# Self- and cross-attention run six sequences apart in one pipeline instead of one after the other

**Profiler page.** The page is one execution under the profiler, slowest core; times in us unless marked ns, Lnnn a source line. Parts: engine busy times, 40 slices in busy tenths (PEclk is TensorE's granted clock), DMA queues, the critical chain, the costliest instruction groups (busy, mean ns, idle before and its releaser), DMA issues. The chain is left out here.

```text
span 730.6 us, 18365 instructions
## 1 busy us (share of the span) xinstructions
PE 668.4 (91%) x6839; PEld 511.6 (70%) x6839; DVE 379.7 (52%) x814; ACT 287.1 (39%) x646; POOL 326.4 (45%) x421
## 2 busy tenths in 40 slices
PE   4799999876899999999875899899999999999997
PEld 4677777545787878787752588667777777777885
DVE  3566654436466666665417899643222222222678
ACT  1455555431244444444533622133433333333321
POOL 2357644343112121211004532567777777776332
PEclk9999999989699999999976999999999999999999
DMA  7000000001121111111006891133333333332871
GB/s 211 14 14 10 10 10 14 14 16 26 21 35 29 34 29 33 30 33 25 11 2 205 220 253 33 32 93 102 106 104 101 102 107 103 102 102 88 286 254 43
DMA packets 49556, 55.85 MB, mean 76 GB/s; under 512 B 8462, under 2 KB 43776, under 8 KB 49472
## 3 DMA queue, kind: packets, MB, share of 16 engines
q1 hardware_dynamic: 39124, 33.16, 17.0%
q0 software_dynamic: 7584, 20.72, 8.9%
q10 hardware_dynamic: 2764, 0.80, 0.5%
HBM read 34.34 MB, written 14.55 MB: 67 GB/s over the span
## 5 line engine op out<-in xcount | busy, mean ns | idle before, releaser
L1555 PE MATMUL s<-wx,routed_out 128*128 x316 | 109.4, 469 | 0.3 <-issue 0.3
L1405 DVE TENSOR_TENSOR routed_out<-s,routed_out 128x176 f32<-128x176 f32 x79 | 27.0, 342 | 142.3 <-ACT routed_out L1252 142.1
L736 ACT ACTIVATE b_pt<-s 128x1024 f32<-128x1024 f32 x64 | 63.5, 1020 | 76.4 <-PE s L788 76.4
L1193 POOL DMA_INDIRECT slot_rows<-stage,dest x79 | 78.1, 989 | 28.9 <-issue 19.8
L1166 POOL DMA_INDIRECT routed_in<-normed_rows,token x79 | 77.2, 977 | 24.0 <-issue 20.6
L1574 PE MATMUL last<-wx,routed_out 88*128 x316 | 81.5, 380 | 0.6 <-DVE routed_out L1410 0.6
L718 DVE TENSOR_REDUCE b_mx<-s 128x8 f32<-128x1024 f32 x32 | 39.2, 1224 | 70.8 <-PE s L833 70.8
L1555 PEld LDWEIGHTS s<-wx,routed_out 128*128 128x128 f32 x316 | 54.8, 193 | 18.2 <-issue 1.7
L1174 POOL TENSOR_TENSOR h_full<-h_full,silu_gate 128x512 f32<-128x512 f32 (+1 forms) x24 | 34.8, 1450 | 69.4 <-ACT h_full L1233 69.4
L1574 PEld LDWEIGHTS last<-wx,routed_out 88*128 88x128 f32 x316 | 53.6, 190 | 5.6 <-issue 1.4
L1258 ACT COPY stage<-last 128x256 f32<-128x256 f32 x79 | 29.4, 372 | 61.5 <-PE last L1574 61.5
(11 more groups left out here) (271 smaller groups left out, 1387.7 us busy)
## 6 DMA issues: line engine op xcount, KB each, us to landing
wx<-slot_rows SPq DMA_DIRECT2D x16, 512.0 KB, 8.8
b_qk<-b_rot SPq DMA_DIRECT2D x128, 32.0 KB
wx<-in_w_gate SPq DMA_DIRECT2D x4, 528.0 KB
wx<-in_w_up SPq DMA_DIRECT2D x4, 528.0 KB
wx<-in_w_down SPq DMA_DIRECT2D x4, 528.0 KB
x_sb<-in_x SPq DMA_DIRECT2D x4, 512.0 KB, 6.4
normed_rows<-stage SPq DMA_DIRECT2D x4, 512.0 KB, 3.6
out<-x_sb SPq DMA_DIRECT2D x16, 128.0 KB, 3.5
```

The source lines that it names most:

```text
L736: nc.scalar.activation(pt[:, c % 2, u].rearrange("p h q -> p (h q)"), s2[:, u].rearrange("p a n -> p (a n)"), ACT.Exp, scale=HD_B ** -0.5) ...
L1193: nc.gpsimd.indirect_dma_start(out=slot_rows[:, :], out_offset=bass.IndirectOffsetOnAxis(ap=dest[:, n:n + 1].bitcast(U32), axis=0), in_=ys ...
L1555: last = nc.tensor.matmul(s2[:, n % 2, 0, 0:2 * FE], xT[:, n % 2, P * k:P * k + P], wx[:, bass.ds(e, 1), 2 * FE * k:2 * FE * k + 2 * FE].r ...
```

**Timings so far.**

- time, median of 3 runs: 738.05 us (737.42 to 744.85)
- profiled execution: time, span of its profile: 732.41 us, 730.6 us
- TensorE busy, share of the span: 91%
- VectorE, ScalarE, GpSimd busy: 52%, 39%, 45%
- TensorE in 95 to 105 us (self-attention): 10.00 of 10 us, granted clock 1.00
- TensorE in 225 to 235 us (cross-attention): 9.72 of 10 us, granted clock 1.00
- mean granted TensorE clock of the execution: 0.958

**Computes.**

```python
x = x + self_attention(layernorm(x))    # 16 query heads of 16, one shared k/v head, causal softmax, output projection
x = x + cross_attention(layernorm(x), ctx, pos)   # 32 heads of 8; q and k turned by tables of cos and sin of pos (rotary), softmax, output projection
x = x + experts(layernorm(x))           # 16 experts, 4 per token, and a shared one
```

**Change tried.** Cross-attention runs in the same steps as self-attention, `LAG = 6` sequences behind: step `t` holds self step `t` and then the cross halves `2(t-6)-1` and `2(t-6)`. Every engine goes through the three units in that order. Since both now use the same PSUM banks in turn, each unit's matmuls wait for what the other pipeline's earlier units still read. Four parts are taken out of their units and put elsewhere: the cross projection (in two halves) and the rotary multiplications stand in the self unit, the first half of the projection in steps 9 to 13 at the end of the even cross unit before it; self-attention's projection and its copies by ScalarE stand in the middle of the odd cross unit; and on SyncE's queue the transfers of the rows of maxima are issued ahead of those that stack heads. The tables of cos and sin are built in another order, both for four sequences at a time. GpSimd's memsets of cross-attention's buffers are moved.

```diff
-BEHIND = 19
+LAG = 6
...
+    def crossed(c):
+        return 2 * (c - 1 - LAG)
+    def table(n):
+        return 1 - n % 2, n // 2
+    def split(c):
+        return 9 <= c <= NB - 3
...
 # self_attention, sync
             sp.dma_start(qa[HD_A:P:32, b % SL], mT[:, b % 2, :]).then_inc(mrow_in[b % 2], 16)
+
+    def sync_stack(sp, c):
         b = c + 4
...
 # self_attention, vector, behind x_added
+        g["cross"]["rotary"](dve, c - LAG + 2)
...
 # self_attention, tensor: shifted
-            need(pe, g["cross"]["xcT_done"], crossed(b))
+            cross = g["cross"]
+            need(pe, cross["max_done"], 2 * cross["halves"](crossed(b) + 3) - 1)
+            need(pe, cross["exp_done"], 2 * cross["halves"](crossed(b)))
+            need(pe, cross["v_out"], cross["upto"](crossed(b) + 2))
+            need(pe, cross["xcT_done"], cross["upto"](crossed(b) + 6))
+            need(pe, cross["oT_done"], cross["upto"](crossed(b) - 4))
 # turn_max
+            need(pe, g["cross"]["max_done"], 2 * g["cross"]["halves"](crossed(b - 1) + 3))
 # values
+            need(pe, g["cross"]["o_normed"], g["cross"]["upto"](crossed(b + 1) - 2))
...
         scores(c + 2, c)
+        other = c - LAG + 2
+        if not split(c):
+            g["cross"]["project"](pe, other, 0, (upto(c + 3), tabled(c), g["cross"]["upto"](crossed(c) - 4)))
...
             last.then_inc(out_done, 1)
+        g["cross"]["project"](pe, other, 1, (upto(c + 3), tabled(c), g["cross"]["upto"](crossed(c) - 4)))
+
+    def project(pe, c):
         b = c + 4
...
-            need(pe, tab_out, min(c, 8))
+            need(pe, tab_out, tabled(c))
+            need(pe, g["cross"]["sin_done"], g["cross"]["upto"](crossed(c) + 6))
+            need(pe, g["cross"]["x_added"], g["cross"]["upto"](crossed(c) - 4))
...
 # cross_attention
+    def beside(c):
+        return (c + 1) // 2 + LAG
...
+    def project(pe, b, part, clear):
+        if not 0 <= b < NB:
+            return
+        qkv, tabs, added = clear
+        pe.wait_ge(xcT_done, b + 1)
+        need(pe, x_added, added)
+        need(pe, before["qkv_out"], qkv)
+        need(pe, before["tab_out"], tabs)
...
 # cross_attention, tensor: shifted
-            if h == 0:
-                pe.wait_ge(before["x_added"], NB)
+            own = beside(h)
+            need(pe, before["max_done"], 2 * before["upto"](own + 2) - 1)
+            need(pe, before["exp_done"], 2 * before["upto"](own))
+            need(pe, before["xnT_done"], before["upto"](own + 5))
+            need(pe, before["oT_done"], before["upto"](own - 2))
+            need(pe, before["x_added"], before["upto"](own - 2))
 # values
             if u == 0:
+                need(pe, before["o_normed"], before["upto"](beside(h + 1) - 1))
                 need(pe, o_normed, b)
...
         shifted(c)
-        turn_max(turned(c))
+        turn_max(turned(c), c)
+        middle(pe)
         values(c - 1)
         scores(c + 3, c)
...
 # attention
+    def halves(t):
+        return [c for c in (2 * (t - LAG) - 1, 2 * (t - LAG)) if b["steps"][0] <= c <= b["steps"][1]]
...
+    def split_step(eng, n, rest, t):
+        def middle(c):
+            return (lambda e: own[rest](e, t)) if self_in(t) and c % 2 else (lambda e: None)
+        if self_in(t):
+            own[n](eng, t)
+            if not any(c % 2 for c in halves(t)):
+                own[rest](eng, t)
+        for c in halves(t):
+            other[n](eng, c, middle(c))
```

More of the change, by code:

```diff
@@ L318, in self_attention @@
     FIRST, LAST = -7, NB + 1
-    g["self"] = {"init": init, "mx": mx, "v": v, "exp_done": exp_done, "x_added": x_added, "xnT_done": xnT_done, "qkv_out": qkv_out,
-                 "max_done": max_done, "mT_out": mT_out, "o_normed": o_normed, "steps": (FIRST, LAST)}
     def there(b):
@@ L326, in upto, with tabled @@
     def upto(b):
-        return min(b, NB - 1) + 1
-    def crossed(t):
-        return (t - 1 - BEHIND + 7) // 2 + 1
+        return max(min(b, NB - 1) + 1, 0)
+    def crossed(c):
+        return 2 * (c - 1 - LAG)
     def tables(c):
         return (c - 1,) if 1 <= c <= 8 else ()
+    def table(n):
+        return 1 - n % 2, n // 2
+    def tabled(c):
+        return max(min(c, 8), 0)
+    def split(c):
+        return 9 <= c <= NB - 3
+    g["self"] = {"init": init, "mx": mx, "v": v, "exp_done": exp_done, "x_added": x_added, "xnT_done": xnT_done, "qkv_out": qkv_out,
+                 "max_done": max_done, "mT_out": mT_out, "o_normed": o_normed, "oT_done": oT_done, "tab_out": tab_out,
+                 "upto": upto, "tabled": tabled, "split": split, "steps": (FIRST, LAST)}
     def first_bank(i):
@@ L416, in vector @@
             for strip in range(4):
-                src = trig[:, n // 4, 4 * (n % 4):4 * (n % 4) + 4, :].unsqueeze(3).broadcast_to([P, 4, 4, 8])
+                part, four = table(n)
+                src = trig[:, part, 4 * four:4 * four + 4, :].unsqueeze(3).broadcast_to([P, 4, 4, 8])
                 nc.vector.tensor_copy(wide[:, n % 2, :, 32 * strip:32 * strip + 32].rearrange("p b (f x) -> p b f x", x=8), src).then_inc(widened, 1)
@@ L442, in scalar @@
             act.wait_ge(tab_done, n + 1)
-            nc.scalar.copy(rope[:, n // 4, 4 * (n % 4):4 * (n % 4) + 4, :].rearrange("p b t -> p (b t)"), mid).then_inc(tab_out, 1)
+            part, four = table(n)
+            nc.scalar.copy(rope[:, part, 4 * four:4 * four + 4, :].rearrange("p b t -> p (b t)"), mid).then_inc(tab_out, 1)
         b = c - 2
@@ L452, in scalar, with scalar_qkv @@
             nc.scalar.copy(xnT[:, b % 2].rearrange("p k t -> p (k t)"), s2[:, 1, 0, 0:D]).then_inc(xnT_done, 1)
+    def scalar_qkv(act, c):
         b = c + 4
@@ L541, in tensor @@
                 pe.wait_ge(exp_done, 2 * c + 2)
+            need(pe, g["cross"]["exp_done"], 2 * g["cross"]["halves"](crossed(c)))
+            need(pe, g["cross"]["oT_done"], g["cross"]["upto"](crossed(c) - 4))
             for k in range(KC):
@@ L581, in tensor @@
             last.then_inc(proj_done, 1)
-    return sync, gpsimd, vector, scalar, tensor
+    return {"sync": sync, "sync_stack": sync_stack, "gpsimd": gpsimd, "vector": vector, "scalar": scalar, "scalar_qkv": scalar_qkv,
+            "tensor": tensor, "project": project}
 def cross_attention(nc, io, g, before, tmp):
@@ L620, in cross_attention @@
     ctx_in = [sem(f"ctx_in{i}") for i in range(2)]
-    (zeroed, init, ln_stats, ln_aggr, eps_done, rstd_done, xn_done, trx_done, xcT_done, proj_done, cos_done, sin_done, rot_done,
+    (zeroed, init, v_init, ln_stats, ln_aggr, eps_done, rstd_done, xn_done, trx_done, xcT_done, proj_done, cos_done, sin_done, rot_done,
      ob_added, vp_done, v_out, s1_done, max_done, mT_done, mT_out, s2_done, exp_done, pv_done, sums_out, tb_done, rc_done,
      o_normed, trO_done, oT_done, out_done, x_added) = (sem("b_s_" + n) for n in (
-        "zeroed", "init", "ln_stats", "ln_aggr", "eps_done", "rstd_done", "xn_done", "trx_done", "xcT_done", "proj_done", "cos_done",
+        "zeroed", "init", "v_init", "ln_stats", "ln_aggr", "eps_done", "rstd_done", "xn_done", "trx_done", "xcT_done", "proj_done", "cos_done",
         "sin_done", "rot_done", "ob_added", "vp_done", "v_out", "s1_done", "max_done", "mT_done", "mT_out", "s2_done", "exp_done",
@@ L629, in cross_attention, with halves, upto @@
     STACK = 16 * 8
-    g["cross"] = {"init": init, "zeroed": zeroed, "mx": mx, "qk": qk, "v": v, "xcT_done": xcT_done, "steps": (FIRST, LAST)}
     def half(h):
         return 0 <= h < NH
+    def halves(h):
+        return max(min(h, NH - 1) + 1, 0)
+    def upto(n):
+        return max(min(n // 2, NB - 1) + 1, 0)
+    def beside(c):
+        return (c + 1) // 2 + LAG
+    g["cross"] = {"init": init, "zeroed": zeroed, "v_init": v_init, "mx": mx, "qk": qk, "v": v, "max_done": max_done, "exp_done": exp_done,
+                  "v_out": v_out, "xcT_done": xcT_done, "oT_done": oT_done, "o_normed": o_normed, "sin_done": sin_done, "x_added": x_added,
+                  "halves": halves, "upto": upto, "steps": (FIRST, LAST)}
     def batch(n):
@@ L658, in sync, with sync_rows @@
             sp.dma_start(qk[HD_B:P:32, b % SL, :, 0, :], mT[:, b % 2, :]).then_inc(mrow_in[b % 2], 16)
+    def sync_rows(sp, c):
         b = batch(c + 5)
@@ L661, in sync @@
             need(sp, s2_done, 2 * (b - SL) + 2)
+            if b < SL:
+                sp.wait_ge(init, b + 1)
             for part in range(2):
@@ L685, in gpsimd, with rotary @@
             nc.gpsimd.tensor_tensor(x[:, b, :], x[:, b, :], g["ob"][:, 1, :], ALU.add).then_inc(ob_added, 1)
+    def rotary(dve, b):
+        if not 0 <= b < NB:
+            return
+        dve.wait_ge(proj_done, b + 1)
+        need(dve, rot_done, 2 * b)
+        dve.wait_ge(before["tab_out"], 2 * (b // 4) + 2)
+        for table, dst, done in ((1, by_cos, cos_done), (0, by_sin, sin_done)):
+            nc.vector.tensor_tensor(dst[:].rearrange("p a w t -> p (a w) t"), mid[:].rearrange("p (a t) -> p a t", a=4),
```

(96 more changed lines are left out.)

**Forecast.** It took the tensor engine to bound attention, with time to win only in the handover: 738 - 24 (handover loss) + 6 (preamble) + 1 (new bank waits) = 721 us, 8 times in 10 between 707 and 737.

**Effect.** The edit cost 2.8% of the run time.

The changed kernel takes 762.15 us (median of 4 runs, 754.16 to 764.80), the kernel before 738.62 us beside it (737.42 to 744.85): 1.0283 times as long, 95% interval 1.0187 to 1.0379. The forecast was 721 us.

The account below looks back on a forecast made before the run.

Parts of the forecast that it names:

- 17 of the 24 won and 7 left: Handover, 135 to 195 us: some 24 of 60 us lost; 6 us for the preamble and 1 us for waits stay.
- TensorE bounds attention: Through attention: tensor engine busy 96 to 100% at full clock while either kind runs alone; vector and scalar engines have slack.
- only at its seams: Only time with TensorE idle or slow can be won; it lies in the handover, 135 to 195 us.
- The step that failed: Handover spread under about ten mixed steps, other sequences' work between dependent parts; it ceases to be a stage.
- the 15 us of idle time that were to be won: Handover, 135 to 195 us: TensorE idle for 15 us over six stretches, part of the 24 us lost.
- The 6 us put down for cross-attention's preamble: Steps 3 to 5: no cross scores yet to cover the wait on the normalised sequence; 6 us stay.
- 1 us for new waits on shared banks: New waits on banks shared by both halves: 1 us in all, since projections fill the gaps.
- The 9 us of lost clock: Handover, 135 to 195 us: 45 busy us at granted clocks of 0.50 to 0.83 are worth about 36.
- the end of attention stays as it is: The drain at the end of attention: claimed unchanged by the lag of six, with no term in the sum.
- The rival that was named: Ten mixed steps stall 2.5 us each on shared PSUM banks: 25 us outweigh 18 won, 745 us; chance of slower 0.12.

Follow-up runs that it names:

- the same filled kernel: The changed kernel with 52 unread matmuls in front of waits in steps 3 to 7: 756.47 us (744.66 to 768.07), 1.0267 times the kernel before.

**Why the prediction was wrong.**

The main cause: the lag of six did not remove the pauses of the handover from self- to cross-attention (135 to 195 us in the kernel before). It cut them into shorter ones and spread them over the first six steps that hold parts of both (3 to 8, 62 to 182 us), and the granted clock was low there for longer. These steps idle for 16.0 us where the handover idled for 15.0, and their 104 busy us at a granted clock of 0.83 are worth about 86, so by this reckoning 18 us go to the clock for 9 in the handover: 34 us lost in place of 24, where the forecast had 17 of the 24 won and 7 left. That the pauses carry a price beyond themselves is shown by filling them: with 78 unread matmuls in the pauses of these steps and of the end of attention the kernel took 743.9 us in place of 762.15 us, 18 us less with more work. With the overlap alone undone, by a lag of 16 sequences, it took 748.5 us, so 13.6 us of the loss go with the lag and some 8 us with the other parts of the change.

That is not the whole loss. Between the two traces attention is 29 us longer, 23 us of TensorE busy longer with the same matmuls and 6 us of idle time. Of these 29 us, 10 are the 34 for 24 of the steps just named and 7 are more idle time behind them (13.9 for 7.2 us), 6 lie in the end of attention and 4 ahead of step 3; the rest is spread. How much of the loss is the low clock and how much the new waits isn't settled: at the same mean granted clock (0.940 and 0.939) the changed kernel still took 12.7 us more (754.2 for 741.5 us), and undoing the overlap took 9.5 us of idle time and 3.5 us of busy time out of the trace.

- That TensorE bounds attention held. At full clock a step with one self unit and two cross halves takes 20.3 us, its parts apart took 7.63 + 12.09 = 19.7 us. So there was nothing to win in the middle of the pipeline, only at its seams, as forecast.
- The step that failed is the one that said that every unit would have work from another sequence between its dependent parts, so that the handover would cease to be a stage. It holds from step 9 on: 182 to 315 us run at 1.00 and idle for 7.9 us of 133. In steps 3 to 8 it doesn't. There cross-attention has its projections and rotary turns, but no or few scores, values and outputs yet. Self-attention's projection waits three times for the rotary multiplications to leave the bank they share (4.2 us), the cross scores wait for row maxima (4.6 us), and the normalised sequences, their copies and those of the values add 4.6 us. So of the 15 us of idle time that were to be won none was.
- The 6 us put down for cross-attention's preamble in steps 3 to 5, with 1 us for new waits on shared banks, were terms of the right kind at less than half their size: 7 us for 16.0. Only the waits seen before were carried over, and not those that the new order makes: the projection's wait for the rotary multiplications is one on a bank that both kinds of attention now share, and alone takes 4.2 us.
- The 9 us of lost clock were counted as won with the idle time. The lost clock doubled instead, to 18 us. From 155 to 165 us TensorE had work for the whole stretch, busy for 10.00 of 10 us, at a granted clock of 0.50.
- That the end of attention stays as it is did not hold in the traces: from the transposed scores of cross half 28 on it took 36.3 us (379.2 to 415.5 us) for 30.1 us (356.2 to 386.3 us), at 0.51 for 0.74 over its last part. With lag 16 the end was slow too (34 us at 0.54), so the lag of six isn't needed for it. What makes the clock fall there, and when, is open.
- From step 9 to cross half 27 TensorE idles for 7 us more than behind the handover in the kernel before, where the forecast had at most its 1 us for new waits. Waiting for shared banks is the smaller part: self-attention's values waited for cross-attention's normalised output twice, 2.2 us in all. The larger part stands in front of waits that are met, as the trace shows nothing that released them: the change lets TensorE pass 1,651 waits ahead of the experts for 1,062; in front of each group of cross-attention's transposed scores stand 11 in place of 6, and in front of 11 of 25 groups it stood for 0.45 us on average, up to 0.61, 4.9 us in all. Without the repeated waits these gaps went and the step took 20.0 us in place of 20.3, but the kernel's 757.2 us are within its scatter. With a lag of 16 the kernel took 1.0143 times the kernel before, and with the repeated waits left out as well 1.0036 times (744.5 us); the intervals of the two overlap, so that share isn't settled.
- The rival that was named, ten mixed steps that stall 2.5 us each behind VectorE's maxima, had the right sign and another mechanism: the wait that it named, of the values for the other pipeline's normalisation, came to 2.2 us where it put 25. The pauses sit in steps 3 to 8, in front of other matmuls, with a low clock beside them.

About 4 of the 29 us lie ahead of step 3, the first with parts of both kinds of attention (it starts at 62.7 us for 58.7 us), in code that the change leaves in its order; with only the handover of the kernel before filled that step began at 62.6 us too, and at 61.2 to 63.8 us in the traces of all other kernels here. The trace of the kernel before is the early one: this is scatter between executions, not the change.

The page "TensorE: Matmul & The Clock Gate" of the Trainium skill says under "What's actually happening" that "the default state is throttled, and activity releases the throttle". The traces agree in part: the granted clock goes to 0.63 and 0.55 behind stretches with TensorE busy for 5.88 and 7.58 of 10 us, and is 1.00 from 182 to 315 us, with the pipeline full; but in the kernel before with its handover filled it was 0.51 over 40 us in which TensorE was busy throughout (195 to 235 us), so activity alone did not bring it back there.

**What to carry to other kernels.**

Where TensorE is the bound, overlapping two pipelines need not remove the seam between them; look at the steps in which the second pipeline fills, list what stands between each pair of dependent parts there, and count those waits, not the ones of the old seam. Price a pause by the clock that follows it as well as by itself: here one seam of 60 us at 0.80, idle for 15 us, lost 24 us, and six busier steps of 120 us at 0.83 lost 34 us. Before an order is changed for the sake of pauses, fill them with unread matmuls and see what the clock gives back; it takes several executions, as the same filled kernel took 744.7 us in one and 768.1 us in another.

**What the runs showed of the hardware.**

Waits that are met are not always free on TensorE: with 11 waits ahead of a group of matmuls it stood for 0.45 us on average with no releaser in front of 11 of 25 groups (4.9 us, from 180 to 385 us) and for nothing in front of the others; with 6 there was no such gap in the same place, and with the repeated ones left out the gaps were gone. That is one trace of each kernel.

One and the same kernel moves with the clock it is granted: the changed kernel took 754.2 us in the execution with a mean granted clock of 0.940 and 764.8 us in that with 0.924; the kernel before took 734.4 us at 0.956 and 741.5 us at 0.939. At nearly the same mean clock (0.940 and 0.939) the changed kernel is 12.7 us longer, so about half of the 23.5 us between the medians doesn't come with a lower mean clock. Whether that half is waits, or a low clock at a worse moment, the runs don't separate.

The clock can stay low while TensorE is busy: 40.00 of 40 us at 0.51 from 195 to 235 us in one execution of the kernel before with its handover filled, and 1.00 in the 10 us behind them.
